# A graph network in one kernel: the first layer aggregates the 128-wide input rows and projects the mean, and degrees are inverted once

## The chip, the core and the metric

The kernel runs on one core of a Trainium2 chip. The metric is the device time of one execution in microseconds (us). TensorE multiplies, VectorE, ScalarE and GpSimd do elementwise work, and SyncE issues most transfers. The engines meet only at semaphores.

## What is computed

The input is x (3125 nodes of 128 features) and a list of 103,125 edges, sorted by destination. Three layers of a mixture of experts run over mean-aggregated neighbours. Cut to what matters (weights of the layer l; 8 experts, 4 weak and 4 strong; the best 2 of a node are used):

```python
z = max(layernorm(x), 0)                                  # 128 wide
deg = clip(segment_sum(ones, dst), 1)
h = z @ W_in + b_in                                       # 256 wide
for l in range(3):
    agg = segment_sum(h[src], dst) / deg
    logits = concat([h, agg]) @ router_W[l] + router_b[l]
    gates = softmax(top_k(logits, 2))
    weak = relu(agg @ weak_W[l] + weak_b[l])
    strong = relu(agg @ strong_W1[l] + strong_b1[l]) @ strong_W2[l] + strong_b2[l]
    h = h + sigmoid(h @ conf_W[l] + conf_b[l]) * (gates over experts)
out = x + h @ W_out + b_out
```

## The kernel before

Nodes lie in NB = 25 blocks of P = 128. The work runs in four stages, each a block of programs, one program per engine, written out by hand. The order on an engine is that of the code.

**Start and collecting (L157 to L788).** x is normalised (`normalise`), transposed, multiplied by W_in (`project`), and the state h (256 wide) is kept as two fp32r halves, `h_parts` = hi and lo (`first_state`, `parts_of_block`), with its own part of layer 0's logits (`transpose_block`, `logits_of_block`, `keep_logits`). At the same time the edge list becomes an adjacency matrix of counts in DRAM (`at_scratch`, 25 pieces of 128 x 3200 fp16). 16 groups of 16 destinations are one body. SyncE fetches the edges of a body's first 8 groups and GpSimd (`fetch`) those of the other 8. VectorE makes keys of them (`keys`), GpSimd their squares (`src_keys`), TensorE turns these (`turn_keys`, twice a body) and forms distances, ScalarE makes one-hots of the sources (`hots`), VectorE one-hots of the destinations (`one_hots`, 5 a group), and TensorE multiplies the two (`window`). GpSimd squares a body's keys one body ahead of the windows that use them. `one_hots` may run 4 groups ahead of `window`. Per block of 128 destinations TensorE also adds up degrees (`degrees`), and VectorE clips and inverts them (`reciprocal_degree`, `rdeg`).

**The layers (L1013 to L1867).** `layers` runs `phase_a`, `phase_b`, `phase_c` in a loop over layers 0 and 1, and the first two once more for layer 2.
- Phase A: for each block of 128 destinations, SyncE loads a piece (800 KB, two buffers `at_in_sb`), ScalarE makes fp32r of it in 5 parts (`convert`), and TensorE multiplies it by all 25 blocks of `h_parts`, 512 columns (hi and lo together), in one PSUM bank (`aggregate`, L1774). VectorE adds the halves and multiplies by `rdeg` (`mean`, L1551 and L1553). Inside the next block's 25 matmuls TensorE transposes the mean (L1746) and forms its logits (L1754). VectorE picks the experts (`choose`, to `member`) and places the rows (`place`). GpSimd scatters each row twice to its experts' slots in DRAM (`scatter`, L1329) and waits until both have landed before the next block. 20 of the 25 blocks also split a piece of the experts' weights (`weights`).
- Phase B: the experts over units of 256 rows, in three fp32r products of hi and lo. GpSimd scatters the results (L1357). The results' buffer `y_sb` lies over `at_in_sb`.
- Phase C: SyncE fetches a block's first result, GpSimd adds the second to it by an accumulating transfer (`add_results`, L988), and VectorE adds both to h (`combine`, L998 and L1003). ScalarE keeps the new hi (L1507), VectorE the new lo (`lower`, L1715), TensorE transposes h for the next layer's logits (L142, L149). The first loads of the next phase A (`load_first`) are issued behind the first four fetches of C.

**The last stage (L1872 on)** combines once more and multiplies by W_out.

## Time and profile before

| | us |
|---|---|
| median of 3 runs (1617.05 to 1620.61) | 1618.55 |
| the profiled execution | 1615.73 |
| its span | 1614.1 |

| stage | from, us | to, us |
|---|---|---|
| start, then collecting | 0 | 355.48 |
| phase A of layer 0, first to last mean | 385.76 | 549.13 |
| phase C of layer 0, first to last combine | 732.41 | 784.35 |
| phase A of layer 1, first to last mean | 803.16 | 963.84 |
| phase C of layer 1, first to last combine | 1131.07 | 1182.80 |
| phase A of layer 2, first to last mean | 1198.40 | 1358.07 |

The profile is of one execution. A row of its timeline has the start, the duration, the engine with its line, the operation with its tiles and shapes, and in brackets the idle time before it and what ended it. TensorE's ends are modelled, and its rows can overlap. The granted clock of TensorE is 1.00 for 2.4 GHz and 0.50 for 1.2 GHz.

### The profile page before, as it was taken

Reading aid. Unit: us, or ns where it says so; the run is one execution under the profiler, and the core shown is the slowest. Engines: PE = TensorE matmul, PEld = TensorE weight load, DVE = VectorE, ACT = ScalarE, POOL = GpSimd, SP = SyncE. Lnnn points to the kernel's source line nnn. Section 1 sums busy time; section 2 is a strip of 40 time slices with the busy share of each in tenths; the row PEclk is TensorE's granted clock in tenths of the full one; section 3 lists DMA queues with packets and bytes.
Section 4 is the critical chain, followed back from the end, with each engine's and each line's share of the span. In section 5 each row is a group of like instructions: output and inputs, shape, how many; then the busy total and the mean of one; then the engine's idle time right before and its main releaser. Section 6 shows DMA issues by size and latency. Waiting matters only on the chain. (4 is left out here: it accounts for less than half of the span.)

```text
span 1614.1 us, 43478 instructions
## 1 busy us (share of the span) xinstructions
PE 1286.1 (80%) x7809; PEld 1001.4 (62%) x7809; DVE 952.6 (59%) x3966; ACT 953.2 (59%) x2177; POOL 573.0 (35%) x684
## 2 busy tenths in 40 slices
PE   4898999976999668965699995695579996679636
PEld 4644444435777458964577774595567775579524
DVE  7798999962666555544366655553536666455334
ACT  3677777764666367853466654674456663567501
POOL 5366455002222243233122233624312322442322
PEclk8899999997999889985699997998569998899855
DMA  2055576564655243226456533523745662442265
GB/s 71 6 153 156 158 198 196 168 210 161 201 200 202 85 140 88 86 62 147 121 168 202 202 125 115 157 66 94 141 127 189 209 203 83 138 117 77 59 136 107
DMA packets 142379, 222.96 MB, mean 138 GB/s; under 512 B 32391, under 2 KB 110239, under 8 KB 142280
## 3 DMA queue, kind: packets, MB, share of 16 engines
q1 hardware_dynamic: 110872, 167.02, 35.0%
q0 software_dynamic: 31408, 54.84, 12.2%
q8 instruction: 35, 0.57, 0.1%
q14 instruction: 64, 0.52, 0.1%
HBM read 130.48 MB, written 96.12 MB: 140 GB/s over the span
## 5 line engine op out<-in xcount | busy, mean ns | idle before, releaser
L1774 PE MATMUL bank<-h_parts,shared 128*128 128x512 f32 x1875 | 491.3, 410 | 28.1 <-ACT shared L1385 28.0
L1774 PEld LDWEIGHTS bank<-h_parts,shared 128*128 128x128 f32 x1875 | 341.6, 191 | 95.5 <-issue 28.6
L1357 POOL DMA_INDIRECT token_results<-at_in_sb,dest x192 | 188.0, 979 | 287.4 <-ACT at_in_sb L1463 254.7
L1329 POOL DMA_INDIRECT slot_inputs<-phase_buffer,slot_now x150 | 147.3, 982 | 386.5 <-DVEq L1607 270.0
L1385 ACT ACTIVATE shared<-at_in_sb 128x640 fp32r<-128x640 f16 x375 | 242.6, 725 | 12.6 <-issue 6.3
L618 DVE TENSOR_SCALAR oh_m<-iota_m,key_m 128x400 f16<-128x400 f16 x980 | 234.7, 317 | 1.6 <-issue 1.1
L716 PE MATMUL bank<-oh_m,oh_s 128*128 128x400 f16 x980 | 198.4, 333 | 22.5 <-DVE oh_m L618 10.5
L716 PEld LDWEIGHTS bank<-oh_m,oh_s 128*128 128x128 f16 x980 | 85.2, 97 | 114.4 <-issue 67.2
L142 PE MATMUL bank<-identf,h_new 128*128 128x128 f32 x200 | 62.4, 412 | 111.8 <-DVE h_new L1003 111.4
L493 ACT ACTIVATE oh_s<-bank 128x512 f16<-128x512 f32 x250 | 143.9, 597 | 0.9 <-PE bank L730 0.5
L480 ACT ACTIVATE piece<-bank 128x400 f16<-128x400 f32 x196 | 99.3, 506 | 66.1 <-PE bank L716 52.3
L1801 PE MATMUL bank<-identf,hT 128*128 128x128 f32 x360 | 67.1, 289 | 85.7 <-ACT hT L1455 84.5
L1399 ACT ACTIVATE phase_buffer<-bank 128x256 f32<-128x256 f32 x75 | 28.9, 386 | 177.3 <-PE bank L1746 177.3
L436 POOL DMA_DIRECT2D ed<-in_edges x96 | 114.1, 1193 | 40.9 <-issue 40.9
L1843 PE MATMUL bank<-w_hi,shared 128*128 128x256 f32 x608 | 117.8, 291 | 1.9
L1825 PE MATMUL bank<-shared,w_hi 128*128 128x256 f32 x608 | 112.2, 287 | 6.7 <-DVE shared L1664 6.7
L142 PEld LDWEIGHTS bank<-identf,h_new 128*128 128x128 f32 x200 | 33.4, 202 | 122.8 <-DVE h_new L1003 117.1
L1687 DVE TENSOR_TENSOR shared<-phase_buffer,shared 128x256 fp32r<-128x256 f32 x152 | 64.7, 426 | 76.0 <-ACT shared L1482 76.0
L1463 ACT ACTIVATE at_in_sb<-at_in_sb,phase_buffer x174 | 82.9, 504 | 40.2 <-DVE at_in_sb L1669 36.7
L1664 DVE TENSOR_TENSOR shared<-bank,shared 128x256 fp32r<-128x256 f32 x180 | 72.9, 423 | 54.4 <-ACT shared L1448 49.8
L1455 ACT ACTIVATE hT<-phase_buffer 128x512 f32 (+1 forms) x93 | 58.7, 631 | 72.6 <-DMA phase_buffer<-slot_inputs 37.4
L1801 PEld LDWEIGHTS bank<-identf,hT 128*128 128x128 f32 x360 | 41.1, 146 | 95.6 <-issue 95.5
(199 smaller groups left out, 2469.2 us busy)
## 6 DMA issues: line engine op xcount, KB each, us to landing
at_in_sb<-at_scratch SPq DMA_DIRECT2D x75, 800.0 KB, 4.8
slot_inputs<-fill SPq DMA_DIRECT2D x24, 1161.0 KB, 8.5
phase_buffer<-slot_inputs SPq DMA_DIRECT2D x96, 258.0 KB, 2.9
at_scratch<-piece SPq DMA_DIRECT2D x25, 800.0 KB, 3.8
stage<-in_pieces SPq DMA_DIRECT2D x60, 256.0 KB
phase_buffer<-token_results SPq DMA_DIRECT2D x48, 128.0 KB, 2.5
phase_buffer<-token_results POOLq DMA_DIRECT2D x48, 128.0 KB, 3.5
token_results<-at_in_sb,dest POOLq DMA_INDIRECT x192
```

Of the source, the lines that this page charges most:

```text
L436: pool.dma_start(ed[:, par, g * CH:(g + 1) * CH, :], edges[bass.ds(first, CAP), :].rearrange("(p k) two -> p k two", k=CH)).then_inc(ed_in ...
L480: nc.scalar.activation(piece[:, slot, :, (gi % GP) * WIN:(gi % GP + 1) * WIN], bank[gi % 4][:, 0:MW].rearrange("p (s d) -> p s d", d=WIN), ...
L493: nc.scalar.activation(oh_s[:, half, GRP * g:GRP * (g + 1)].rearrange("p c n -> p (c n)"), bank[6 + g % 2][:], ACT.Relu).then_inc(hot_s_re ...
L618: last = nc.vector.tensor_scalar(oh_m[:, gi % HOTS, c], iota_m[:], key_m[:, par, s:s + 1], None, ALU.is_equal)
L716: last = nc.tensor.matmul(bank[gi % 4][:, 0:MW], oh_s[:, half, gi * CH + c], oh_m[:, gi % HOTS, c], start=(c == 0), stop=(c == CH - 1))
L1329: nc.gpsimd.indirect_dma_start(out=slot_x[:], out_offset=bass.IndirectOffsetOnAxis(ap=slot_now[:, v % 2, k:k + 1], axis=0), in_=agg_out[:, ...
L1357: nc.gpsimd.indirect_dma_start(out=results[:], out_offset=bass.IndirectOffsetOnAxis(ap=dest[:, q, s:s + 1], axis=0), in_=y_sb[:, q, s], in ...
L1385: last = nc.scalar.activation(at_r[:, u].rearrange("p s d -> p (s d)")[:, cols], at[:, cols], ACT.Copy)
L1774: last = nc.tensor.matmul(bank[u][:, 0:2 * H], at_r[:, slot, s, :], h_parts[:, s].rearrange("p k f -> p (k f)"), start=(a + s == 0), stop= ...
L1801: last = nc.tensor.transpose(bank[x_bank[s]][:, k * P:(k + 1) * P], x_now[:, s, k * P:(k + 1) * P], identf[:])
L1825: last = nc.tensor.matmul(bank[unit_bank[f]][:, 0:TOK], w[:, NWEAK + KH * (e - NWEAK) + k, f * P:(f + 1) * P], a[:, k].rearrange("p s n -> ...
L1843: last = nc.tensor.matmul(bank[3 + s][:, 0:H], a[:, f, s * P:(s + 1) * P], w[:, q, cols], start=(f + j == 0), stop=(f == KF - 1 and j == 2))
```

## The change

In layer 0 the neighbours' mean is taken over z (128 wide), and W_in is applied to the mean, since both are linear. A node without edges gets no b_in, for which `has_edge` = min(degree, 1) stands.

1. At the start z is kept as two fp32r halves of 128 columns (`z_parts`, in the memory of `h_parts`). Layer 0's logits come from the transposed z with a product of W_in and the router (`wr_sb`, made once by `input_routes` from transposed W_in and b_in). State, its projection, transposes and logits leave this stage. `gidx` has 196 columns instead of 980.
2. GpSimd's order at the start: edges of body 0, then the tables, key squares of body 0, edges of bodies 1 and 2, key squares of body 1.
3. Degrees are only copied per block (`keep_degree`). Clipping and inverting is done once for all at the end of collecting.
4. Phase A of layer 0: 25 matmuls of 256 columns per block; the mean of z (`mean_input`); one transpose of 128 columns; logits through `wr_sb` and a projection by W_in (`logits_and_mean`), and behind `choose` the projected mean with b_in on VectorE (`mean_projected`). Ahead of the first block 25 small additions complete the logits with b_in's part.
5. Phase C of layer 0 makes the first state itself: halves joined (`join_z`), transposed (`turn_z`), kept (`keep_z`), and b_in and the projection put in PSUM (`first_state`), where `combine` takes it. This phase is unrolled.
6. `y_sb` gets memory of its own (over `stage`), and `load_first` of the next layer is issued at the end of phase B's row loads. The loop over layers is written out.

```diff
-                counted((iota_m, [[1, MW]], 1, 0), (expert_no, [[1, NE]], 0, 0), (region_0, [[REGION, NE]], 0, 0),
-                        (gidx, [[1, GROUPS], [0, CH]], 0, 0))
-                pool.drain().then_inc(s_tables, 1)
+                counted((gidx, [[1, GROUPS]], 0, 0))
+                pool.drain().then_inc(s_gidx, 1)
...
-                for par in range(2):
-                    fetch(par, par)
-                with pool.Fori(0, BODIES // 2 - 1) as i:
+                fetch(0, 0)
+                nc.gpsimd.memset(key_k[:], 0.0)
+                nc.gpsimd.memset(keyT[:], 1.0)
+                counted((iota_m, [[1, MW]], 1, 0), (expert_no, [[1, NE]], 0, 0), (region_0, [[REGION, NE]], 0, 0))
+                pool.drain().then_inc(s_tables, 1)
+                pool.wait_ge(keys_ready, 3)
+                src_keys(0, SLOTS)
+                fetch(1, 1)
+                fetch(2, 0)
+                turn(0, 1)
+                with pool.Fori(1, BODIES // 2 - 1) as i:
...
+                def z_parts(b):
+
+                    nc.vector.tensor_scalar(z_all[:, b, 0:P], x_all[:, b, :], 0.0, None, ALU.max)
                     dve.drain()
-                    parts_of_block(dve, b, b % 2)
+                    nc.vector.scalar_tensor_tensor(z_all[:, b, P:2 * P], x_all[:, b, :], 0.0, z_all[:, b, 0:P],
+                                                   ALU.max, ALU.subtract)
...
+                def keep_degree(k, slot):
                     dve.wait_ge(deg_done, k + 3)
-                    nc.vector.tensor_scalar(rdeg[:, bass.ds(k, 1)], bank[4 + slot][:, 0:1], 1.0, None, ALU.max)
-                    dve.drain()
-                    nc.vector.reciprocal(rdeg[:, bass.ds(k, 1)], rdeg[:, bass.ds(k, 1)]).then_inc(rdeg_ready, 1)
+                    nc.vector.tensor_copy(rdeg[:, bass.ds(k, 1)], bank[4 + slot][:, 0:1]).then_inc(rdeg_ready, 1)
...
+                nc.vector.tensor_scalar(has_edge[:], rdeg[:], 1.0, None, ALU.min)
+                nc.vector.tensor_scalar(rdeg[:], rdeg[:], 1.0, None, ALU.max)
+                dve.drain()
+                nc.vector.reciprocal(rdeg[:], rdeg[:])
...
+                def first_logits(b):
+                    pe.wait_ge(zT_ready, b + 1)
+                    nc.tensor.matmul(bank[2][:, b * NE1:(b + 1) * NE1], h0[:, b % 2], wr_sb[:, 0], start=True, stop=True
+                                     ).then_inc(first_done, 1)
...
-        def combine(dve, y_got, l, b, v, i, rows=P, between=None):
-
-            n = NB * (l + 1) + b
+        def combine(dve, y_got, l, b, v, i, rows=P, between=None, first=None):
+
+            n = NB * l + b
             R = slice(0, rows)
             hold(dve, hT_done, n + 1)
-            hi, lo = (t[R, bass.ds(b, 1)].rearrange("p o f -> p (o f)") for t in (h_hi, h_lo))
-            nc.vector.tensor_tensor(h_new[R, v % 2], hi, lo, ALU.add)
+            if first is None:
+                hi, lo = (t[R, bass.ds(b, 1)].rearrange("p o f -> p (o f)") for t in (h_hi, h_lo))
+                nc.vector.tensor_tensor(h_new[R, v % 2], hi, lo, ALU.add)
             if between is not None:
                 between()
             dve.drain()
+            if first is not None:
+                hold(dve, first, b + 1)
             hold(dve, summed[v], got_count(l, v, i))
-            nc.vector.tensor_tensor(h_new[R, v % 2], h_new[R, v % 2], y_got[R, v], ALU.add).then_inc(new_ready, 1)
+            old = h_new[R, v % 2] if first is None else bank[v % 2][R, 0:H]
+            nc.vector.tensor_tensor(h_new[R, v % 2], old, y_got[R, v], ALU.add).then_inc(new_ready, 1)
             return dve.drain()
...
-            y_sb = at_in_sb[:].rearrange("p u s d -> p (u s d)")[:, 0:4 * YRING * H].bitcast(F32).rearrange(
-                "p (u s f) -> p u s f", u=YRING, s=2)
+            stage_f = sb2("stage", [P, 2 * YRING * H], F32)
+            stage = stage_f[:, 0:4 * H].rearrange("p (u f) -> p u f", u=2)
+            y_sb = stage_f[:].rearrange("p (u s f) -> p u s f", u=YRING, s=2)
...
-                with eng.Fori(0, LAYERS - 1) as l:
+                for l in range(LAYERS - 1):
...
+                    if not last:
+                        load_first(l + 1)
...
-                    for v in range(GOT):
-                        fetch_block(sp, y_got, l, v, v, P)
+                    fetch_results(sp, y_got, l)
                     every_quad_sent()
-                    load_first(l + 1)
-                    with sp.Fori(1, (NB - 1) // GOT) as i:
-                        for v in range(GOT):
-                            fetch_block(sp, y_got, l, GOT * i + v, v, P)
-                    fetch_block(sp, y_got, l, NB - 1, 0, LROWS)
...
+                    def keep_z(b):
+                        act.wait_ge(z_turned, b + 1)
+                        nc.scalar.activation(zT_now[:, b % 2], bank[2 + b % 2][:, 0:P], ACT.Copy).then_inc(zT_kept, 1)
...
+                        for b in range(NB):
+                            nc.vector.scalar_tensor_tensor(h_logits[:, b], wr_sb[:, 3], has_edge[:, b:b + 1], h_logits[:, b],
+                                                           ALU.mult, ALU.add)
+                        dve.drain()
...
+                    def mean_input(b, u):
+
+                        n = NB * l + b
+                        hold(dve, agg_done, n + 3)
+                        hold(dve, agg_free, n + 1)
+                        nc.vector.tensor_scalar(mz_hi[:], bank[u][:, 0:P], rdeg[:, bass.ds(b, 1)], None, ALU.mult)
+                        dve.drain()
+                        nc.vector.scalar_tensor_tensor(mz[:], bank[u][:, P:2 * P], rdeg[:, bass.ds(b, 1)], mz_hi[:],
+                                                       ALU.mult, ALU.add).then_inc(mz_ready, 1)
+
+                    def mean_projected(b, u):
+                        n = NB * l + b
+                        hold(dve, mp_done, n + 1)
+                        mean_of = agg_out[:, bass.ds(b % AGG, 1), 0, 0:H].rearrange("p o f -> p (o f)")
+                        nc.vector.scalar_tensor_tensor(mean_of, b_in_sb[:], has_edge[:, bass.ds(b, 1)], bank[6 + u][:, 0:H],
                                                        ALU.mult, ALU.add).then_inc(agg_ready, 1)
...
+                        if l == 0:
+                            mean_input(b, u)
+                        else:
+                            mean(b, u)
                         if q is not None:
                             weights(u, q)
                         if end != 0:
                             place(b - 1, 1 - u)
                         choose(b, end == NB - 1)
+                        if l == 0:
+                            mean_projected(b, u)
...
+                    def join_z(b):
+
+                        if b >= 2:
+                            dve.wait_ge(z_turned, b - 1)
+                        nc.vector.tensor_tensor(z_now[:, b % 2], z_all[:, b, 0:P], z_all[:, b, P:2 * P], ALU.add
+                                                ).then_inc(z_joined, 1)
+
+                    def between(b, u):
+                        lower(b - 1, u)
+                        if l == 0 and b + 3 < NB:
+                            join_z(b + 3)
...
+                    def transpose_input(b, u):
+                        n = NB * l + b
+                        pe.wait_ge(mz_ready, n + 3)
+                        hold(pe, aT_ready, n + 1)
+                        nc.tensor.transpose(bank[2 + u][:, 0:P], mz[:], identf[:]).then_inc(aT_done, 1)
+
+                    def logits_and_mean(b, u):
+                        n = NB * l + b
+                        hold(pe, aT_ready, n + 3)
+                        hold(pe, lg_taken, n + 1)
+                        nc.tensor.matmul(bank[4][:, 0:NE1], aT[:, u, 0], wr_sb[:, 1], start=True, stop=True).then_inc(lg_done, 1)
+                        hold(pe, agg_ready, n + 1)
+                        nc.tensor.matmul(bank[6 + u][:, 0:H], aT[:, u, 0], w_in_sb[:], start=True, stop=True).then_inc(mp_done, 1)
+
+                    width = 2 * P if l == 0 else 2 * H
+                    turn_mean, to_logits = (transpose_input, logits_and_mean) if l == 0 else (transpose_mean, logits)
...
-                                elif a == 0 and s == 6 and end != 0:
-                                    transpose_mean(b - 1, 1 - u)
-                                elif a == 0 and s == 12 and end != 0:
-                                    logits(b - 1, 1 - u)
+                                elif a == 0 and s == (8 if l == 0 else 6) and end != 0:
+                                    turn_mean(b - 1, 1 - u)
+                                elif a == 0 and s == (17 if l == 0 else 12) and end != 0:
+                                    to_logits(b - 1, 1 - u)
...
+                    def turn_z(b):
+                        pe.wait_ge(z_joined, b + 1)
+                        if b >= 2:
+                            pe.wait_ge(zT_kept, b - 1)
+                        nc.tensor.transpose(bank[2 + b % 2][:, 0:P], z_now[:, b % 2], identf[:]).then_inc(z_turned, 1)
+
+                    def first_state(b):
+
+                        pe.wait_ge(zT_kept, b + 1)
+                        if b >= 2:
+                            pe.wait_ge(new_ready, b - 1)
+                        at = bank[b % 2][:, 0:H]
+                        nc.tensor.matmul(at, identf[:], b_in_sb[:], start=True, stop=False)
+                        nc.tensor.matmul(at, zT_now[:, b % 2], w_in_sb[:], start=False, stop=True).then_inc(first_projected, 1)
+
                     def step(b, u):
-                        n = NB * (l + 1) + b
+                        n = NB * l + b
                         transpose_block(pe, n, u, bank[6 + u][:, 0:H])
-                        logits_of_block(pe, n - 1, 1 - u, l + 1, bank[5 - u][:, 0:NE1])
-
-                    transpose_block(pe, NB * (l + 1), 0, bank[6][:, 0:H])
-                    with pe.Fori(0, TRIPS) as i:
-                        for k in range(2):
-                            step(2 * i + 1 + k, 1 - k)
-                    logits_of_block(pe, NB * (l + 2) - 1, 0, l + 1, bank[4][:, 0:NE1])
+                        if l == 0 and b + 2 < NB:
+                            first_state(b + 2)
+                        if l == 0 and b + 3 < NB:
+                            turn_z(b + 3)
+                        if not isinstance(b, int) or b > 0:
+                            logits_of_block(pe, n - 1, 1 - u, l + 1, bank[5 - u][:, 0:NE1])
```

GpSimd at the start. `ed` are edges, `gidx` the group numbers, `key_k` and `key_sq` the keys and squares. Before, all tables stand ahead of the edges:

```order
L410 MEMSET vtotal 128x1
L411 MEMSET key_k 128x480
L412 MEMSET keyT 128x256
L350 IOTA iota_m 128x400
L350 IOTA expert_no 128x8
L350 IOTA region 128x8
L350 IOTA gidx 128x980
L435 TENSOR_LOAD start_row
L435 ISA x2
L436 ISA
L436 DMA ed<-in_edges 128x10
```

And now, from the small iota on; the left out rows are the first eight transfers:

```order
L354 IOTA gidx 128x196
L436 TENSOR_LOAD start_row
...
L437 DMA ed<-in_edges 128x10
L451 MEMSET key_k 128x480
L452 MEMSET keyT 128x256
L354 IOTA iota_m 128x400
L354 IOTA expert_no 128x8
L354 IOTA region 128x8
L423 CAST key_k<-src_k 128x40 x4
L426 TENSOR_TENSOR key_sq<-key_k 128x80 x2
L430 TENSOR_TENSOR key_k<-key_sq 128x40 x2
L436 TENSOR_LOAD start_row
```

The tables and body 0's squares stand behind body 0's edges, and the edges of body 1, which followed at once, stand behind the squares.

VectorE in phase A of layer 0, from the middle of `choose` of one block to the mean of the next. `phase_buffer` holds the mean. Before:

```order
L1568 TENSOR_TENSOR dz<-top 128x1
L1570 CAST idx_f<-idx 128x2
L1571 ISA
L1571 COPY phase_buffer<-token_no 128x2
L1574 TENSOR_TENSOR hots<-expert_no,idx_f 128x16
L1580 TENSOR_TENSOR member<-hots 128x8
L108 ISA
L108 REGISTER_ALU
L1551 ISA
L1551 TENSOR_SCALAR phase_buffer<-bank,rdeg 128x256
L1553 SCALAR_TENSOR_TENSOR phase_buffer<-bank,rdeg,phase_buffer 128x256
```

And now:

```order
L1638 CAST idx_f<-idx 128x2
L1639 COPY phase_buffer<-token_no 128x2
L1642 TENSOR_TENSOR hots<-expert_no,idx_f 128x16
L1648 TENSOR_TENSOR member<-hots 128x8
L1621 SCALAR_TENSOR_TENSOR phase_buffer<-b_in_sb,has_edge,bank 128x256
L1215 UNCONDITIONAL_BRANCH
L1215 ISA
L113 REGISTER_ALU
L1612 ISA
L1612 TENSOR_SCALAR phase_buffer<-bank,rdeg 128x128
L1614 SCALAR_TENSOR_TENSOR phase_buffer<-bank,rdeg,phase_buffer 128x128
```

Between `member` and the next mean there is one operation of 256 columns more, and the two of the mean have 128 columns.

TensorE in phase C of layer 0; `h_new` is the combined state, `bank` PSUM. Before:

```order
L142 MATMUL bank<-identf,h_new 128x128 x2
L146 REGISTER_ALU
L149 ISA
L149 MATMUL bank<-route_sb,hT 128x9
L149 ISA
L149 MATMUL bank<-route_sb,hT 128x9
L139 ISA
L142 MATMUL bank<-identf,h_new 128x128 x2
```

And now, where `phase_buffer` holds z and its transpose:

```order
L140 MATMUL bank<-identf,h_new 128x128 x2
L1973 MATMUL bank<-b_in_sb,identf 128x256
L1974 MATMUL bank<-w_in_sb,phase_buffer 128x256
L1965 MATMUL bank<-identf,phase_buffer 128x128
L147 MATMUL bank<-route_sb,hT 128x9 x2
L140 MATMUL bank<-identf,h_new 128x128 x2
```

Between a block's transposes and the logits of the block before stand two products of 256 columns and a transpose for the blocks to come.

## Rows read from the trace of the kernel before

**Rows 1.** a table of stretches: busy us, (xinstructions), granted clock, DMA share, GB/s

```profile
455.43:475.46 20.03, 20.03 (x103) 15.61 (x100) 12.81 (x70) 13.64 (x27) 5.89 (x6) 1.00 0.60 202
735.00:784.00 49.00, 31.54 (x138) 28.27 (x138) 27.68 (x69) 22.36 (x68) 18.40 (x21) 0.50 0.61 112
1000.00:1040.00 40.00, 27.06 (x199) 23.88 (x200) 22.06 (x61) 26.05 (x63) 23.96 (x25) 1.00 0.55 162
32.00:36.00 4.00, 4.00 (x18) 3.62 (x19) 3.54 (x11) 2.28 (x9) 1.96 (x4) 0.50 0.12 7
```

**Rows 2.** the timeline of the start: start us, us, engine, line, operation, [idle <-releaser]

```profile
26.70 3.84 POOL L350 IOTA gidx<- 128x980 f32 x1
29.59 35.85 SPq L299 DMA_DIRECT2D ed<-in_edges  x24
...
49.82 0.20 DVE L595 TENSOR_SCALAR src_hi<-ed 128x80 int32<-128x80 int32 x1
...
55.11 0.65 PE L723 MATMUL bank<-identf,key_k 128*120 128x128 f32 x2 [4.84 <-POOLq L430]
...
75.54 13.09 DVE L618 TENSOR_SCALAR oh_m<-iota_m,key_m 128x400 f16<-128x400 f16 x55
79.23 13.33 POOL L436 DMA_DIRECT2D ed<-in_edges  x8 [1.46 <-issue]
80.91 0.27 PE L723 MATMUL bank<-identf,key_k 128*120 128x128 f32 x1
```

**Rows 3.** the timeline of VectorE, one degree in collecting

```profile
88.91 0.16 DVE L624 TENSOR_SCALAR rdeg<-bank 128x1 f32<-128x1 f32 x1 [0.28 <-PE bank L739]
```

**Rows 4.** the timeline of VectorE, one block of A of layer 0

```profile
455.43 0.48 DVE L1551 TENSOR_SCALAR phase_buffer<-bank,rdeg 128x256 f32<-128x256 f32 x1 [1.35 <-PE bank L1774]
...
456.39 0.69 DVE L1543 TENSOR_TENSOR w_lo<-stage,w_hi 128x512 f32 x1
...
462.10 0.48 DVE L1551 TENSOR_SCALAR phase_buffer<-bank,rdeg 128x256 f32<-128x256 f32 x1 [1.14 <-PE bank L1774]
```

**Rows 5.** the timeline of TensorE in B, strong experts, 256-column matmuls

```profile
641.06 0.40 PE L1843 MATMUL bank<-w_hi,shared 128*128 128x256 f32 x2
...
641.42 0.40 PE L1843 MATMUL bank<-w_hi,shared 128*128 128x256 f32 x2
```

**Rows 6.** the timeline of GpSimd, last scatters of A of layer 0

```profile
554.17 0.98 POOL L1329 DMA_INDIRECT slot_inputs<-phase_buffer,slot_now  x1 [0.30 <-issue]
...
558.06 0.98 POOL L1329 DMA_INDIRECT slot_inputs<-phase_buffer,slot_now  x1 [2.91 <-issue]
```

**Rows 7.** the timeline of VectorE, first and last mean of A of layer 0

```profile
385.76 0.48 DVE L1551 TENSOR_SCALAR phase_buffer<-bank,rdeg 128x256 f32<-128x256 f32 x1 [0.48 <-issue]
...
549.13 0.48 DVE L1551 TENSOR_SCALAR phase_buffer<-bank,rdeg 128x256 f32<-128x256 f32 x1 [1.39 <-PE bank L1774]
```

**Rows 8.** C of layer 0: timeline, landings, page part 6; TensorE at the start

```profile
732.41 0.42 DVE L1003 TENSOR_TENSOR h_new<-h_new,phase_buffer 128x256 f32<-128x256 f32 x1 [15.29 <-DMA phase_buffer<-token_results]
...
784.35 0.42 DVE L1003 TENSOR_TENSOR h_new<-h_new,phase_buffer 53x256 f32<-53x256 f32 x1 [0.32 <-DMA phase_buffer<-token_results]
...
DMA to landing us min/median/max: 6.0/7.5/7.9
...
phase_buffer<-token_results POOLq DMA_DIRECT2D x48, 128.0 KB, 3.5
...
37.75 1.06 PE L706 MATMUL bank<-w_in_sb,h 128*128 128x256 f32 x2
38.60 0.63 PE L142 MATMUL bank<-identf,h_new 128*128 128x128 f32 x2
```

**Rows 9.** the timeline of VectorE, first means of layers 1 and 2

```profile
803.16 0.48 DVE L1551 TENSOR_SCALAR phase_buffer<-bank,rdeg 128x256 f32<-128x256 f32 x1 [9.06 <-PE bank L1774]
...
1182.80 0.42 DVE L1003 TENSOR_TENSOR h_new<-h_new,phase_buffer 53x256 f32<-53x256 f32 x1 [1.00 <-DMA phase_buffer<-token_results]
...
1198.40 0.48 DVE L1551 TENSOR_SCALAR phase_buffer<-bank,rdeg 128x256 f32<-128x256 f32 x1 [9.17 <-PE bank L1774]
```

247 lines of the change are left out of this document (144 added, 103 removed).

## The prediction, made before the changed kernel was run

> **What bounds the kernel now.** I read the table of stretches first, then the timeline at the joints between stages. The kernel runs collecting (to 355 us), then three layers, each with aggregation (A), experts (B) and, between layers, combining (C). [Rows 1] show how different these are. In three blocks of layer 0's A TensorE is busy all 20.03 us at the full clock, VectorE 12.81 and ScalarE 13.64 (4.55 a block), DMA share 0.60: TensorE bounds A, at 6.68 us a block ([rows 4], 455.43 to 462.10). In C TensorE is at the lower clock (0.50), busy 31.54 of 49 us, and a chain VectorE, ScalarE, VectorE sets the pace. The start is one line of handovers [rows 2]: edges land, VectorE makes keys (49.82), GpSimd makes their squares, TensorE turns them (55.11, after 4.84 us idle). One-hots flow from 75.54. In collecting VectorE and TensorE are both nearly always busy and pace each other.
>
> **Part 1, the start.** SyncE's 24 edge transfers take 35.85 us, 1.50 each, from 29.59 [rows 2]; the eighth leaves at 40.1 and I take it as landed at 42. VectorE now has three narrow operations a block and no wait for TensorE, so it is through 17 blocks before that: its keys move from 49.82 to about 42.2. GpSimd's half is in time, as the 3.84 us iota in front of it is cut to a fifth and the rest goes behind its first eight transfers. From keys to turned keys 5.3 us, so TensorE turns at 47.5 instead of 55.11, and only ten distance groups remain before the first window (about 54.5).
> But the second body's edges from GpSimd (and its keys) now stand behind the first key squares. Eight at 1.25 us or so from 49 land at 60, keys end at 62.3, and the third group of one-hots starts there instead of at 75.54: 13 us early. Behind them GpSimd also has the third body's eight transfers. Beside one-hots eight took 13.33 us (79.23), so the squares that TensorE needs in the middle of block 0 (turned at 80.91 before) come at 76 to 78. Here a new wait takes back over half of the gain: TensorE goes on 3.5 to 5 us earlier, with VectorE up to four groups ahead of it, which yields 1 to 2.7 us more. Take **-6.0**; bounds -3 (no lead used) and -12 (GpSimd not slowed).
> The row of 13.33 us for eight says what stepping beside one-hots costs GpSimd. The Trainium skill (GPSIMD Engine Reference, Specifications) has the SBUF interfaces shared with VectorE, with contention against its two-port modes. By that rule the eight transfers put forward would be slow only while one-hots run, and since these stop after four groups, GpSimd would be done about 2 us earlier than by the row: -8 for this part instead of -6.
>
> **Part 2, degrees.** Maximum and reciprocal, 0.16 each with a drain between [rows 3], keep VectorE for 0.31 us a block; a copy without drain leaves 0.08, so 0.23 x 24 = 5.5 us of VectorE. Every second block VectorE waits about 1 us for TensorE's degrees, and that cover eats its saving. I take half or less, -2.5, bounds 0 and -5.5. The three operations and one drain at the end cost 0.2: **-2.3**.
>
> **Part 3, A of layer 0.** Matmuls drop from 512 to 256 columns. [Rows 5] show 256-column fp32r matmuls at the full clock: three in 0.36 us, 0.12 each with their weights (641.06 to 641.42). Twenty-five give 3.0 us; with the transpose, the narrow logits, the projection (256 columns in fp32, 0.85 at the lower clock by [rows 8], so 0.43) and the ranks TensorE needs about 4.3 us. It stops being the bound. What is late next is VectorE, which goes through one block in order: 6.67 us from mean to mean less 1.14 of waiting for TensorE is 5.53 (455.43 to 462.10, [rows 4]). The mean is 128 wide now: 0.26 less. A new operation, the projected mean (256 wide from PSUM, 0.48 in its row, 0.40 in the way), stands behind choose: 5.7 us a block, 5.1 in the blocks without weights (the row of 0.69 at 456.39, 0.6 in the way). ScalarE stays below at 4.55. GpSimd's scatter has a floor of its own: two issues of 0.98, 0.30 between, and 2.91 until the rows have landed: 5.2 us ([rows 6]). So 20 x 5.7 + 4 x 5.2 = 134.8 us from the first mean to the last, against 163.4 (385.76 to 549.13, [rows 7]): -28.6. Ahead of the first mean stand 25 small additions to the logits, which nothing hides, as VectorE is released late and TensorE then waits for its mean: at a little over half the 0.16 of [rows 3], 2.3 us. The last block has the projection in its tail, +0.3. **-26.0.** Bounds: 5.2 us in all blocks (-36), and 6.2 (-12), if loads of the same 800 KB at a higher rate than share 0.60 lengthen landings by 1 us.
>
> **Part 4, C of layer 0.** Before: 24 steps from 732.41 to 784.35, 51.9 us, 2.16 each. The sum of the two halves of h leaves VectorE, but it stood in the shadow of ScalarE's copy; join_z goes into the chain, +0.2, about what the unrolled loop gives back. TensorE gets far more: two fp32 products of 256 columns (0.85 each at the lower clock, 37.75 to 38.60, [rows 8]) and a transpose 0.2, with 0.4 + 0.7 of old work: 3.06 us at 1.2 GHz, over the 2.16 of the chain; 1.55 at 2.4 GHz. It starts low as now [rows 1]. I let six blocks pass until it rises (in the first stage TensorE worked from 28 to 41 us at the lower clock, from 32 to 36 without a gap, [rows 1]): 6 x 3.06 + 18 x 2.15 = 57.1, +5.2. The loads of the next layer's first two blocks move into B. They started at 726.9, in the middle of the first four accumulates, which took 6.0 to 7.9 us to land ([rows 8]) where 3.5 is usual; the first combine then comes 2.3 earlier and the second another 0.9. In B the last scatters may wait for those loads, but GpSimd is busy with empty scatters until 725 anyway, which covers 3 us. -3.2. Together **+2.0**; bounds -7 (full clock throughout) and +18 (24 x 3.06).
>
> **Part 5, the other layers.** C of layer 1 has the same moved loads: **-3.2**, bounds 0 and -4. The loop over layers is gone. From the last combine to the first mean of A took 18.81 us through the branch back (784.35 to 803.16) and 15.60 without it (1182.80 to 1198.40, [rows 8, 9]): **-3.2**, bounds -1 and -4.
> That 3.2 us is a row's difference. The Trainium skill (Runtime: NRT & Kernel Launch, Instruction fetch mechanics) says that a taken branch outside the fetched window stalls on a fetch. By it unrolled code would also gain inside C, where a loop's end costs VectorE some 0.7 us in every fourth block, 4 us in all: C would be at -2 instead of +2, and the total 1576.
>
> **The sum.** -6.0 - 2.3 - 26.0 + 2.0 - 3.2 - 3.2 = -38.7 us. The profiled execution took 1615.73 with a span of 1614.1 and is 2.8 below the median of 1618.55. The sum taken from its span gives 1575.4, from the median 1579.9: I say **1580**. Experts and the last stage keep their times.
>
> **Rivals.**
> - *Landings bind A.* The scatter floor of 5.2 us already lies near 5.7; half of it is landing. With more load on the DMA engines it becomes 6.2: 24 x 6.2 = 148.8, that is 12 to 14 more: 1593. For it: share 0.60 now, 0.70 at 5.7 us a block. Against it: place waits only for the scatter before the last. Chance 0.14.
> - *C at the lower clock throughout.* TensorE would be the bound at 3.06 us: +16.3 on the forecast, 1596. For it: C is at 0.50 now. Against it: it would then never pause, and in the first stage the clock did rise. 0.13.
> - *VectorE is shorter than I think*, constants in place of registers: A at 5.3, start at -9: 1566 to 1570. 0.12.
> - *The start doesn't do what it says*: TensorE waits for the second squares until 81 as before. 1586, inside the forecast's own width (1570 to 1590); its chance of 0.08 is counted apart.
> - *Slower.* TensorE's pauses of over 1 us in each block of A let the clock fall to 1.2 GHz there and in C. A block then needs 25 x 0.21 + 1.6 = 6.9 us of TensorE: 24 x 6.9 + 2.6 = +5 on A instead of -26, +18 in C; with the rest at -14.7 this is +9 or 1628. It decides once nearly all of both stages run low. Against it: beside the weak experts (1000 to 1040, [rows 1]) TensorE is busy only 27.06 of 40 us, at the full clock. 0.03.
>
> The remaining 0.50 is the forecast. The range has to reach the two slow rivals and the short one: **1560 to 1602**. A measurement here tells about 0.2% (3.2 us) from no change. Faster 0.95; within it 0.02 (landings and low clock together); slower 0.03.
>
> **What would show it.** Right: one-hots of the third group near 62; a wait of TensorE for key squares in block 0; 5.5 to 5.9 us from mean to mean in layer 0 with TensorE idle ahead of its transpose and VectorE never; the first accumulates landing in 4 us; 15 to 16 us from the last combine to layer 1's first mean. Wrong: VectorE waiting for scatters or ScalarE for loads in A, TensorE busy at 0.50 through all of C, or experts slower because of the two loads.

## The result, and the profile after

The changed kernel takes 1577.34 us (median of 4 runs, 1568.09 to 1580.65), the kernel before 1618.78: a ratio of 0.9735, 95% interval 0.9691 to 0.9778. The forecast was 1580, in 1560 to 1602. Five more executions (`same_again`, below) had a median of 1572.78, beside 1621.31 of the kernel before. The profiled execution took 1568.09 us with a span of 1566.5; it is the shortest of the nine. Its difference of 47.6 us from the trace before lies between those of the two pairs of medians, 41.4 and 48.5.

Measured from mean to mean and combine to combine, as in the table of before, the difference lies here (negative is time saved; the first two lines together are the end of collecting, 355.48 to 342.95):

| stretch | before | after | difference | forecast |
|---|---|---|---|---|
| start, to the keys of body 2 | 95.36 | 85.99 | -9.4 | -6.0 |
| rest of collecting | 260.12 | 256.96 | -3.2 | -2.3 |
| to the first mean of A0 (A of layer 0) | 30.28 | 32.66 | +2.4 | +2.3 |
| A0, first to last mean | 163.37 | 138.78 | -24.6 | -28.6 |
| to the first combine of C0 | 183.28 | 183.78 | +0.5 | -2.9 |
| C0 | 51.94 | 52.55 | +0.6 | +5.2 |
| to the first mean of A1 | 18.81 | 14.42 | -4.4 | -3.2 |
| A1 | 160.68 | 157.82 | -2.9 | 0 |
| to the first combine of C1 | 167.23 | 165.16 | -2.1 | -3.2 |
| C1 | 51.73 | 49.71 | -2.0 | 0 |
| from there to the last combine | 424.65 | 422.12 | -2.5 | 0 |

The measured column adds up to -47.6, that of the forecast to its -38.7.

The timelines of the start, first VectorE's. They answer to [rows 2]:

```profile
42.95 0.20 DVE L600 TENSOR_SCALAR src_hi<-ed 128x80 int32<-128x80 int32 x1 [8.38 <-DMA ed<-in_edges]
...
50.02 2.44 DVE L624 TENSOR_SCALAR oh_m<-iota_m,key_m 128x400 f16<-128x400 f16 x10
59.93 8.46 DVE L624 TENSOR_SCALAR oh_m<-iota_m,key_m 128x400 f16<-128x400 f16 x35
```

GpSimd's:

```profile
57.36 0.54 POOL L437 DMA_DIRECT2D ed<-in_edges  x1 [0.96 <-issue]
...
65.57 0.54 POOL L437 DMA_DIRECT2D ed<-in_edges  x1 [0.62 <-issue]
...
93.41 7.93 POOL L437 DMA_DIRECT2D ed<-in_edges  x1 [0.93 <-issue]
```

TensorE's turns of keys:

```profile
49.59 0.66 PE L748 MATMUL bank<-identf,key_k 128*120 128x128 f32 x2
...
69.96 0.44 PE L748 MATMUL bank<-identf,key_k 128*120 128x128 f32 x1 [4.52 <-POOLq L431]
```

Keys start at 42.95 (forecast 42.2), the third group's one-hots at 59.93 instead of 75.54 (forecast 62), and then TensorE stands still for 4.52 us for the second squares, as said, but these come at 69.96, not at 76 to 78. The eight transfers from 57.36 to 65.57 take 1.17 each, from 59.93 on beside one-hots without a pause. The copy of a degree (91.75) starts the next one-hots 0.07 later.

Later in collecting seven transfers from 93.41 take 11.17 us, but not evenly. The first is held for 7.93 us, to 101.34, and the other six take 3.24 us together. VectorE's run of one-hots had ended at 101.23:

```profile
98.81 2.42 DVE L624 TENSOR_SCALAR oh_m<-iota_m,key_m 128x400 f16<-128x400 f16 x10
```

The eight of 13.33 us of the kernel before [rows 2] are of the same kind. The first was held to 88.75, where VectorE's run had ended at 88.63, and the DMA engines were idle meanwhile (the third row has the columns of [rows 1]; the share is 0.00 from 85 to 87 us):

```profile
79.23 9.52 POOL L436 DMA_DIRECT2D ed<-in_edges  x1 [1.46 <-issue]
85.75 2.88 DVE L618 TENSOR_SCALAR oh_m<-iota_m,key_m 128x400 f16<-128x400 f16 x12
85.00:87.00 2.00, 2.00 (x12) 1.00 (x12) 2.00 (x10) 1.86 (x4) 2.00 (x1) 1.00 0.00 0
```

So 13.33 us by eight is no rate: it is one held transfer and seven of 0.54 us.

The table of stretches, columns as in [rows 1]: two of the start, the middle of A0, and C0.

```profile
57.00:66.00 9.00, 8.25 (x33) 3.30 (x32) 7.66 (x36) 6.44 (x14) 4.24 (x8) 1.00 0.14 9
93.00:105.00 12.00, 10.00 (x76) 5.15 (x73) 9.39 (x42) 8.40 (x19) 11.17 (x7) 1.00 0.62 169
430.00:450.00 20.00, 14.92 (x112) 13.47 (x111) 14.93 (x86) 16.03 (x32) 6.14 (x7) 1.00 0.72 232
698.00:751.00 53.00, 42.46 (x254) 36.28 (x254) 25.00 (x70) 29.07 (x93) 18.87 (x22) 0.95 0.59 109
```

In A0 TensorE is no longer the bound: 14.92 of 20 us. In C0 the clock is at 0.95, not 0.50: it reads 0.50 up to 702.5 us, 4.3 us behind the first combine, and 1.00 from there. VectorE in A0, the additions and then one block (answers to [rows 4, 7]):

```profile
371.75 3.56 DVE L1586 SCALAR_TENSOR_TENSOR h_logits<-wr_sb,has_edge,h_logits 128x9 f32<-128x9 f32 x25
375.61 0.35 DVE L1612 TENSOR_SCALAR phase_buffer<-bank,rdeg 128x128 f32<-128x128 f32 x1 [0.31 <-issue]
```

```profile
439.55 0.48 DVE L1621 SCALAR_TENSOR_TENSOR phase_buffer<-b_in_sb,has_edge,bank 128x256 f32<-128x256 f32 x1
439.98 0.35 DVE L1612 TENSOR_SCALAR phase_buffer<-bank,rdeg 128x128 f32<-128x128 f32 x1
...
445.64 0.35 DVE L1612 TENSOR_SCALAR phase_buffer<-bank,rdeg 128x128 f32<-128x128 f32 x1
```

The wait of TensorE in A0 (engine, line waited for: us in total, times, longest):

```profile
PE bank L1867 <- DVE member L1648: 24.2, 20, 1.6
```

From mean to mean 5.66 us (439.98 to 445.64; forecast 5.7), the means without idle time in front, and TensorE waits for `member` in nearly every block: VectorE is the bound. The turn of the loop, every fourth block, takes 6.06 to 6.35, which TensorE's surplus hid before (6.76 beside 6.68); the forecast had left this out. And the last scatters:

```profile
515.99 0.98 POOL L1357 DMA_INDIRECT slot_inputs<-phase_buffer,slot_now  x1 [3.89 <-ACT phase_buffer L1433]
...
520.97 0.98 POOL L1357 DMA_INDIRECT slot_inputs<-phase_buffer,slot_now  x1 [2.72 <-issue]
...
525.94 1.00 POOL L1357 DMA_INDIRECT slot_inputs<-phase_buffer,slot_now  x1 [2.70 <-issue]
527.24 0.98 POOL L1357 DMA_INDIRECT slot_inputs<-phase_buffer,slot_now  x1 [0.31 <-issue]
```

GpSimd issues its last scatter 12.85 us after the last mean (514.39); before it was 10.22 (559.35 after 549.13). As the trace reads, the projected mean is the reason: it is ready only behind `choose`, half a block later than the old mean. At the third block from the end (515.99) GpSimd waits 3.89 us for ScalarE's copy of it, and the last two follow at the scatter's own floor, 5.0 us apart.

The stretch to the first combine of C0 hides what the moved loads gave. GpSimd's last scatter of B and the first combine, first before (the combine is in [rows 8]), then after:

```profile
724.45 0.98 POOL L1357 DMA_INDIRECT token_results<-at_in_sb,dest  x1 [0.41 <-issue]
```

```profile
693.06 0.98 POOL L1385 DMA_INDIRECT token_results<-stage,dest  x1 [0.39 <-issue]
698.17 0.42 DVE L1027 TENSOR_TENSOR h_new<-bank,phase_buffer 128x256 f32<-128x256 f32 x1 [11.49 <-DMA phase_buffer<-token_results]
```

From the end of the one to the start of the other it is 4.13 us instead of 6.98 (in layer 1: 3.90 instead of 6.70). The +0.5 of the stretch is +2.6 in the tail of A0, +0.7 in between, and -2.85 here.

### The profile page after: what moved, and what is told of

The parts are those of the page before. It is cut to its first block and busy times, and to the rows that moved or that the text cites. A ratio compares the mean times of both kernels' runs of the same rounds, so it can differ in the third digit from the quotient of the medians.

```text
span 1566.5 us, 42432 instructions
## 1 busy us (share of the span) xinstructions
PE 1223.1 (78%) x7779; PEld 966.3 (62%) x7779; DVE 934.5 (60%) x3971; ACT 947.8 (61%) x2154; POOL 557.9 (36%) x684
## 3 DMA queue, kind: packets, MB, share of 16 engines
q1 hardware_dynamic: 110872, 167.02, 37.4%
## 5 line engine op out<-in xcount | busy, mean ns | idle before, releaser
L1880 PE MATMUL bank<-h_parts,shared 128*128 128x512 f32 (+1 forms) x1875 | 423.7, 374 | 25.2 <-ACT shared L1413 25.2
L1880 PEld LDWEIGHTS bank<-h_parts,shared 128*128 128x128 f32 x1875 | 315.6, 195 | 69.6 <-issue 25.7
L1385 POOL DMA_INDIRECT token_results<-stage,dest x192 | 187.6, 977 | 288.1 <-ACT stage L1494 255.5
L437 POOL DMA_DIRECT2D ed<-in_edges x96 | 106.6, 1114 | 48.3 <-issue 48.3
L140 PE MATMUL bank<-identf,h_new 128*128 128x128 f32 x150 | 44.7, 395 | 86.6 <-DVE h_new L1027 86.5
L1428 ACT ACTIVATE phase_buffer<-bank 128x256 f32<-128x256 f32 (+1 forms) x75 | 26.2, 349 | 137.1 <-PE bank L1835 107.1
L1494 ACT ACTIVATE stage<-stage,phase_buffer x174 | 82.7, 503 | 39.6 <-DVE stage L1742 35.9
L1930 PEld LDWEIGHTS bank<-shared,w_hi 128*128 128x128 f32 x608 | 95.8, 196 | 8.6 <-issue 7.5
```

Source lines behind the costliest of these rows:

```text
L437: pool.dma_start(ed[:, par, g * CH:(g + 1) * CH, :], edges[bass.ds(first, CAP), :].rearrange("(p k) two -> p k two", k=CH)).then_inc(ed_in ...
L1385: nc.gpsimd.indirect_dma_start(out=results[:], out_offset=bass.IndirectOffsetOnAxis(ap=dest[:, q, s:s + 1], axis=0), in_=y_sb[:, q, s], in ...
L1880: last = nc.tensor.matmul(bank[u][:, 0:width], at_r[:, slot, s, :], z_all[:, s, 0:width], start=(a + s == 0), stop=(a == len(passes) - 1 a ...
L1930: last = nc.tensor.matmul(bank[unit_bank[f]][:, 0:TOK], w[:, NWEAK + KH * (e - NWEAK) + k, f * P:(f + 1) * P], a[:, k].rearrange("p s n -> ...
```

## The experiments

Twelve kernels were run beside the kernel before. Where an edit starts from the changed kernel, its stretches are compared with those of the two traces of that kernel.

**The same kernel again.** No edit.

> The changed kernel once more, nothing edited. Its first four executions spread from 1568.1 to 1580.7 us, 12.6 us, where the kernel before spread over 3.6; the profiled one was the shortest, with a span of 1566.5. If the spread sits in one stage (one theory: TensorE's clock in layer 0's stages, which now have pauses), a trace with a span of 1574 to 1579 shows that stage 8 to 12 us longer at a lower granted clock, and the others within 1 us. If it is spread out (the rival), every stage is some tenths of a per cent longer. Median expected 1577, ratio to the kernel before 0.974.

1572.78 us (1572.3 to 1573.77), ratio 0.9699 (0.9677 to 0.9721). Collecting ends at 343.24, A0 takes 138.10 and all other stretches are within 0.7 us (behind C1 1.3 longer), but for C0 with 55.56 (against 52.55) and the stretch ahead of it with 185.48. In C0 four steps take 3.09 to 3.44 us. The clock is at 0.70 from 725 to 742 us and at 0.50 from 731 to 740, where TensorE is busy all the time:

```profile
725.00:742.00 17.00, 14.77 (x68) 12.64 (x67) 6.24 (x19) 7.29 (x25) 6.14 (x8) 0.70 0.59 109
734.00:737.00 3.00, 3.00 (x12) 2.53 (x12) 1.05 (x3) 1.20 (x4) 0.88 (x1) 0.50 0.54 103
```

That is the 3.06 us a block that the forecast had for TensorE at 1.2 GHz, but for a few blocks in the middle. C0 is one place of the spread; the next runs showed more. No execution here was as long as the three slower ones of the first four (1575.61 to 1580.65), so what made those long has no trace of its own. Among the eleven traces with the changed A0 it takes 138.1 to 138.9 in seven, 139.8 and 140.6 in two with edits in A0, and 143.72 and 147.37 in `degrees` and `loop_form`, which edit nothing there.

**GpSimd's order at the start undone.**

```diff
                 fetch(0, 0)
+                fetch(1, 1)
...
                 pool.drain().then_inc(s_tables, 1)
-                pool.wait_ge(keys_ready, 3)
-                src_keys(0, SLOTS)
-                fetch(1, 1)
-                fetch(2, 0)
-                turn(0, 1)
-                with pool.Fori(1, BODIES // 2 - 1) as i:
+                with pool.Fori(0, BODIES // 2 - 1) as i:
```

> GpSimd's order of the kernel before at the start: edges of bodies 0 and 1, the tables, then the loop with key squares of body 0 and edges of body 2. All else as changed. Theory of the prediction: the order brings the start forward; without it the first key squares are 7 us later (51 instead of 44.2 us), TensorE turns them at 56.5 instead of 49.6, the end of collecting moves from 342.95 to 349 or so: +6. Rival, from the trace after: TensorE stands still at 65.4 to 69.96 us for the squares of body 1 anyway; in the old order these come at 67 to 70, as only eight transfers stand ahead of them, so TensorE is late at the first turn and not at the second, and the end of collecting moves by less than 1.5 us.

1572.87 us (1566.49 to 1578.88), ratio 0.9711 (0.9682 to 0.9741). Collecting ends at 340.43 us, 2.5 to 2.8 sooner than with the new order. (In `all_four` and `without_mean_on_act`, below, which also have the old order, it ends at 341.05 and 342.64.) TensorE's turns of keys:

```profile
54.48 0.65 PE L744 MATMUL bank<-identf,key_k 128*120 128x128 f32 x2 [5.46 <-POOLq L431]
...
69.95 0.27 PE L744 MATMUL bank<-identf,key_k 128*120 128x128 f32 x1
```

The first turn is 4.9 us later, the second at the same time and without a wait. The rival holds, and more: the new order is worth nothing. As the traces read, and no run takes it apart, the gain of the start is that VectorE is through its 25 blocks early and that the second body's keys do not stand behind the first windows.

**The form of the early transfers.**

```diff
-                fetch(1, 1)
-                fetch(2, 0)
-                turn(0, 1)
+                with pool.Fori(0, 1) as z:
+                    fetch(z + 1, 1)
+                    fetch(z + 2, 0)
+                    turn(z, 1)
```

> The changed kernel, with the sixteen transfers of bodies 1 and 2 and the second squares at the start in a loop of one turn, so that their addresses come from a register of the loop as in the rest of collecting. In the trace after, 24 transfers written out take 1.17 us each even beside one-hots (57.4 to 66.1 us), those in the loop 1.6 each (seven in 11.17 us from 93.41). Theory A, the form costs: sixteen take 26 us instead of 18.5, TensorE turns the second squares at 77 instead of 69.96 (the prediction had 76 to 78), and the end of collecting moves by +4 to +7 us. Theory B, contention with VectorE's one-hots costs: the form changes nothing, 69.96 stays, the end moves by less than 1 us.

1578.66 us (1569.7 to 1582.07), ratio 0.9719 (0.9682 to 0.9757). The transfers still take 1.17 us, the second turn comes at 70.30, collecting ends at 343.74. Theory A falls. Its total is long because of A0, 147.37 us, where VectorE's last operation ahead of a scatter waits until an older one has landed:

```profile
DVE slot_now L1675 <- POOLq L1363: 7.6, 6, 2.6
```

The landings that the first rival named are real, but bind only in some executions. From issue to landing a scatter of A0 took 3.8 us here, 3.6 in `degrees` and 3.0 in the first trace (medians); the clock in A0 was 0.95, 0.96 and 0.97, so the clock is not what tells them apart.

**Degrees inverted one by one.** `keep_degree` becomes maximum, drain and reciprocal again (`has_edge` is then made from the inverted degrees, so it comes out as 1/degree and scales b_in wrongly: up to the end of collecting the work is the one wanted, behind it the kernel runs on other values).

> Degrees clipped and inverted one by one again, as in the kernel before; only has_edge is made at the end. Prediction's step: 2.3 us. In the traces body by body the lead over the kernel before grows from 9.4 us at body 2 to 12.7 at the last. Theory: that growth is this step, so the end of collecting moves by +2.5 to +3.4 us. Rival: VectorE's wait for TensorE's degrees eats it, under 1 us, and the growth has another source.

1580.46 us (1578.59 to 1587.08), ratio 0.9758 (0.9726 to 0.979). Collecting ends at 345.81 against 342.95 to 343.74 in the five traces with this order at the start and no held transfer in it: +2.1 to +2.9. Shown, at the forecast's size (2.3).

**The projected mean on ScalarE.**

```diff
+                        nc.scalar.activation(agg_out[:, bass.ds(b % AGG, 1), :, 0:H].rearrange("p o k f -> p (o k) f"),
+                                             bank[6 + u][:, 0:H].unsqueeze(1).to_broadcast([P, 2, H]), ACT.Copy
+                                             ).then_inc(agg_ready, 1)
...
-                        if l == 0:
-                            mean_projected(b, u)
...
+                        nc.tensor.matmul(bank[6 + u][:, 0:H], identf[:], b_in_sb[:], start=True, stop=False)
```

b_in is added here for every node, also for one without edges.

> In layer 0's A the projected mean leaves VectorE: TensorE adds b_in by a product with the identity (for every node, has_edge is left out there; 0.43 us more a block), and ScalarE copies the mean from PSUM to both places in one operation of 512 elements instead of one of 256 (+0.2 a block). Theory, VectorE's order bounds A: 5.66 - 0.43 = 5.23 us a block with weights, 6.1 - 0.43 where the loop turns; first to last mean 138.1 to 138.9 becomes 129 (124 to 131), the end -9. Rival, the scatters bind (two issues, gap and landing took 5.0 in the last blocks of A): A stays above 133 and VectorE's slot_now waits for GpSimd in most blocks.

1579.87 us (1576.25 to 1589.32), ratio 0.9777 (0.9738 to 0.9817): no gain. The blocks that run freely take 5.40 to 5.54 us, but others 6.2 to 7.8, and A0 takes 140.58. The theory's 129 fell. VectorE waited 7.1 us for GpSimd's landings, six times, so the rival is in it, though not in most blocks. Its last scatter comes 17.36 us after the last mean.

**A lagged wait for the scatters.**

```diff
+                    def landed(b, par, turn):
+                        hold(pool, scattered[par], 32 * ((NB - EVEN if par else EVEN) * l + turn + 1))
+                        pool.sem_inc(agg_free, 1)
...
-                        hold(pool, scattered, 32 * (n + 1))
-                        pool.sem_inc(agg_free, 1)
+                        if before is not None:
+                            landed(b - 1, 1 - par, before)
```

> GpSimd waits for the landing of the scatters of the block before, not of the block just issued; two semaphores by turns. In the five traces of the changed phase A of layer 0, it lasts 138.8, 138.1, 138.9, 147.4 and 143.7 us from first to last mean, and in the two long ones landing takes 3.6 and 3.4 us in the middle instead of 2.9, and VectorE's slot_now waits 7.6 us for GpSimd. Theory: landing sets the long cases only. Then A0 is 136 to 139 in every trace, blocks of 7 to 8 us are gone, and the spread of the times falls from 12 us to under 6; the tail from the last mean to the first unit of B shrinks by 2. Rival, TensorE's clock sets the long cases: A0 still reaches 143 or more, with a granted clock under 0.95. In layers 1 and 2, where TensorE bounds A, less than 1 us changes.

1567.33 us (1565.02 to 1573.12), ratio 0.9676 (0.9648 to 0.9703). A0 takes 139.78 with no block above 6.45 us, VectorE's wait for GpSimd is gone from its list (as it is in the two later kernels with this wait), and the last scatter comes 11.73 us after the last mean (12.85 and 13.08). The spread is 8 us, not under 6. Its trace shows where part of that comes from, since collecting ended at 347.26. GpSimd at the start:

```profile
60.51 0.54 POOL L437 DMA_DIRECT2D ed<-in_edges  x1 [0.62 <-issue]
61.69 7.72 POOL L437 DMA_DIRECT2D ed<-in_edges  x4 [0.64 <-issue]
```

The last four transfers took 7.72 us instead of 4.7, beside VectorE's one-hots (59.43 to 67.69, 35 in a row): one was held to 67.80, and the other three took 1.61. TensorE then turned the second squares at 73.03 after 8.19 us of waiting. `loads_in_c` shows the same (four in 7.79 us, TensorE's turn at 73.94, collecting ends at 347.44), the other six traces with this order do not. So a held transfer as in the row of 13.33 us [rows 2] comes here too, in two traces of eight.

**Two orders on VectorE.**

```diff
-                        for b in range(NB):
-                            nc.vector.scalar_tensor_tensor(h_logits[:, b], wr_sb[:, 3], has_edge[:, b:b + 1], h_logits[:, b],
-                                                           ALU.mult, ALU.add)
+                        nc.vector.tensor_tensor(extra, wr_sb[:, 3].unsqueeze(1).to_broadcast([P, NB, NE1]),
+                                                has_edge[:].unsqueeze(2).to_broadcast([P, NB, NE1]), ALU.mult)
+                        dve.drain()
+                        nc.vector.tensor_tensor(h_logits[:], h_logits[:], extra, ALU.add)
...
+                        if l == 0 and b + 3 < NB:
+                            join_z(b + 3)
                         lower(b - 1, u)
-                        if l == 0 and b + 3 < NB:
-                            join_z(b + 3)
```

> Two edits in different stages. (1) The 25 small additions ahead of A of layer 0 (3.56 us in the trace) become two operations of 225 elements, about 0.7 us: from the end of collecting to the first mean 32.7 becomes 29.8. (2) In C of layer 0 join_z goes ahead of lower in VectorE's order, where VectorE waits for ScalarE's high part anyway. Theory, the chain VectorE, ScalarE, VectorE sets 2.05 us a block and join_z has 0.15 to 0.2 in it: steps fall to 1.90 and C0 by 3 to 4 us (from 51.3 to 55.6). Rival: TensorE or the accumulating transfers set the pace, steps stay at 2.05 or only move into the waits.

1571.2 us (1566.06 to 1572.18), ratio 0.9694 (0.9664 to 0.9724). To the first mean 30.56 us instead of 32.66 and 32.85: -2.2. In C0 undisturbed steps fall from 2.05 to 1.83 to 1.94, but C0 as a whole takes 53.95. VectorE's waits in C0, first of the changed kernel, then here:

```profile
DVE h_parts L1788 <- ACT h_parts L1538: 17.9, 24, 1.4
DVE h_new L1027 <- DMA phase_buffer<-token_results: 15.2, 6, 11.5
```

```profile
DVE h_new L1027 <- DMA phase_buffer<-token_results: 17.9, 9, 11.0
DVE h_parts L1790 <- ACT h_parts L1538: 7.6, 15, 1.4
```

The wait for ScalarE shrank by 10.3 us, and that for the accumulated results came 9 times instead of 6 and is 2.7 longer (3.2 without the first, of 11.5 and 11.0, which lies ahead of C0). So the chain did set 2.05, and C0's transfers are close behind it. The 3 to 4 us that C0 was to gain did not come; what it gains in the end is not settled by these, and the median (1571.2) is not told from that of the changed kernel run again (1572.78).

**All of it together**, with GpSimd's old order, **and the same without the mean on ScalarE.**

> The changed kernel with the mean kept by ScalarE, the lagged wait, the two orders, and GpSimd's old order at the start (which ended collecting 2.5 us sooner). Sum if all hold: -9 -2 -3 -3.5 -2.5 = -20 on 1573 to 1577: 1555, ratio to the kernel before 0.96. If ScalarE becomes the bound of A of layer 0 (4.9 us a block) or the landings still bind: 1563.

1560.35 us (1556.22 to 1563.17), ratio 0.9635 (0.9609 to 0.9662), 5 us above the sum of the parts.

> The four edits of before less the one on the projected mean: the changed kernel with the lagged wait, the two orders and GpSimd's old order at the start. In the trace with all four, A of layer 0 took 138.4 us as without any: blocks of 5.39 us stand beside blocks of 6.2 to 6.9, where ScalarE waits for a load (1.26 us) and TensorE then runs nine matmuls in 2.23 us instead of 1.38. Theory: at 5.4 us a block the loads bind and the mean on ScalarE gave nothing, so this kernel is as fast, 1558 to 1562, with A0 at 136 to 139. Rival: it did give its 3 to 6 us and another stretch took them, then this one is at 1565.

1562.59 us (1561.57 to 1566.37), ratio 0.9648 (0.963 to 0.9666), A0 138.16 (138.41 with the mean on ScalarE). Both beat the changed kernel, and the mean on ScalarE adds nothing that can be told in the total. It shortens the tail of A0 (the last scatter comes 9.56 us after the last mean instead of 11.67), but not A0. Why not, ScalarE and TensorE in `all_four` show, at a load and some 10 us behind it:

```profile
444.60 3.25 ACT L1418 ACTIVATE shared<-at_in_sb 128x640 fp32r<-128x640 f16 x5 [1.26 <-DMA at_in_sb<-at_scratch]
```

```profile
442.14 1.37 PE L1892 MATMUL bank<-h_parts,shared 128*128 128x256 f32 x9
...
454.43 2.23 PE L1892 MATMUL bank<-h_parts,shared 128*128 128x256 f32 x9
```

At 5.39 us a block the load of 800 KB has not landed when ScalarE wants it (1.26 us), and VectorE gets its block late. TensorE then waits 1.29 us for `member` (to 452.88), and runs its nine matmuls from 454.43 in 2.23 us instead of 1.37, at the lower clock (0.53 from 454.4 to 457 us). Blocks of 6.2 to 6.9 us pay for the short ones. That the late load is what starts this is read from the order of the rows; no run took it away.

**The moved loads undone.** `load_first` goes from the end of B's row loads back behind C's first four fetches.

> The changed kernel with the first two loads of the next A issued behind C's first four fetches again, as in the kernel before. The prediction's step had -3.2 us for each of the two places. Theory: the first combine of C0 and of C1 comes 2 to 3 us later (from the last mean of A: C1 165.1 becomes 167.2 to 168), the first accumulates land in 6 to 8 us again; from the last combine to the next first mean nothing changes (14.4 to 15.4). Together +4 to +6. Rival: the accumulates were slow for another reason (the last scatters of B beside them); then both stretches stay within 0.7 us and the moved loads gave nothing.

1581.96 us (1578.41 to 1590.73), ratio 0.9779 (0.9749 to 0.981). GpSimd's last scatter of B and the first combine of C0:

```profile
698.30 0.98 POOL L1389 DMA_INDIRECT token_results<-stage,dest  x1 [0.41 <-issue]
705.89 0.43 DVE L1027 TENSOR_TENSOR h_new<-bank,phase_buffer 128x256 f32<-128x256 f32 x1 [14.24 <-DMA phase_buffer<-token_results]
```

From the end of the one to the other it is 6.61 us, and 6.67 in layer 1, as in the kernel before (6.98 and 6.70); all ten traces with the loads moved have 3.81 to 4.13 in both layers. So the moved loads give 2.5 to 2.9 us in each layer here, and the rival falls. The second combine of C1 comes another 0.7 sooner with them (2.15 behind the first, 2.86 here). In the longer stretches this is hard to see: to the first combine of C1 it is 167.02 us instead of 165.16 and 164.98, but `two_orders`, which has the loads moved, takes 167.09. 4 us of the total are the held transfer at the start named above.

**The kernel before with its loop over layers written out**, and nothing else.

```diff
-                with eng.Fori(0, LAYERS - 1) as l:
+                for l in range(LAYERS - 1):
```

> The kernel before with the loop over layers 0 and 1 written out, and nothing else. The prediction's step: -3.2 us, from the last combine of C0 to the first mean of A1 (18.81 becomes 15.6). The changed kernel also gained 2.0 us within C1 (51.73 to 49.7), 2.9 in A1 (160.68 to 157.8) and 1.85 in A2 (159.67 to 157.8), which was forecast as nothing. Theory: writing out also removes the registers of the layer from the waits, so C1 falls by 2 and A1 by 1, but A2, which was written out before, stays at 159.7: total -6 to -7. Rival: A1 and A2 gained from another part (memory places or transfers), then both stay at 160.7 and 159.7.

1608.6 us (1602.98 to 1609.88), ratio 0.9928 (0.9909 to 0.9948): -11.5 us, over three times the forecast's term. VectorE from C0 to A1, before and here:

```profile
793.32 0.17 DVE L1532 COPY next_slot<-region 128x8 f32<-128x8 f32 x1 [7.37 <-issue]
```

```profile
780.95 0.17 DVE L1532 COPY next_slot<-region 128x8 f32<-128x8 f32 x1 [2.95 <-POOLq L960]
...
790.09 0.48 DVE L1551 TENSOR_SCALAR phase_buffer<-bank,rdeg 128x256 f32<-128x256 f32 x1 [8.57 <-PE bank L1774]
```

From the last combine to A1's first mean it is 13.70 us (18.81), 5.1 less: the 7.37 us of issue ahead of the next layer's first row are gone, and 2.95 us of waiting for GpSimd stand there. A0 is 3.7 shorter, of which 2.7 is its first block (9.26 before, 6.52 here; granted clock from 386 to 400 us 0.76 before, 1.00 here), A1 1.05, C1 0.6, where 2 were expected. A2 stays at 159.61. So the loop's own part that the trace shows is some 6.7 us; that the first block's 2.7 belong to it is not shown, as it took 7.86 in `places`, which keeps the loop. The Trainium skill (Runtime: NRT & Kernel Launch, Instruction fetch mechanics) names a taken branch outside the fetched pages as a stall; the 7.37 us at the join fit that, though no row tells a fetch from other costs, and a join without the branch takes less also than [rows 8, 9] had said.

**Places in memory.** The kernel before, with `has_edge`, `w_in_sb`, `b_in_sb` and `wr_sb` placed as in the changed one.

> The kernel before, with the four small tiles that the change keeps through the layers (has_edge, w_in_sb, b_in_sb, wr_sb, 2.3 KB of a partition) put where it has them; two of them are not used. Nothing else is edited. It moves all tiles behind them in memory by as much. In A of layers 1 and 2 one matmul of aggregate takes 396 ns in the kernel before, also with its loop written out, and 389 in the changed one, which makes 6.57 us a block of 6.66 and 1.85 us in A2 alone. Theory: the place of shared (the matmuls' weights) does it, so 389 ns appear here, A2 goes from 159.67 to 157.8 and the total falls by 4 to 6 us. Rival: another part of the change does it (the larger stage tile, the order of transposes), 396 ns and 159.7 stay, the total within 1.5 us of the kernel before.

1609.8 us (1607.03 to 1612.06), ratio 0.9944 (0.9927 to 0.9961). One matmul of `aggregate` (least, median, most ns), of the kernel before and here, in A2:

```profile
L1774 PE MATMUL bank<-h_parts,shared x189: 389/396/482, 1249.7 to 1299.7; 128*128 128x512 f32 x189
```

```profile
L1776 PE MATMUL bank<-h_parts,shared x230: 387/389/487, 1239.7 to 1299.8; 128*128 128x512 f32 x115
```

389 ns instead of 396, A2 157.81 instead of 159.67: A2 of the changed kernel to a hundredth. A1 takes 159.35 instead of 160.68. The rival falls: 1.85 us of A2 come from where the tiles happen to lie. The median falls by 9 us, more than the 4 to 6 expected, and the rest of that was not taken apart. Which tile's place it is was not tried, so that it is the place of `shared` is not shown.

## Why the prediction was right, and where it was not

The total (1577.34 against 1580, and 1572.78 in the five further executions) and the mechanism hold: A0 carries the gain, VectorE is its new bound, TensorE idles ahead of `member`. But the steps missed on both sides. In the traces the stretches for which the sum had a term come to -40.2 us against its -38.7, since the misses cancelled, and that is luck. On top come 7.4 us in A1, in C1 and behind it, for which the sum had nothing.

- *Start* (-6.0): -9.4. The step that failed is "Beside one-hots eight took 13.33 us": the eight in question took 9.4. The row was taken as a rate, but it is one transfer that was held for 9.52 us until VectorE's one-hots paused, and seven of 0.54. In two traces of eight one was held in this place as well, with TensorE's turn at 73 to 74 (forecast 76 to 78), and that costs 4 us. That GpSimd's new order was a help is wrong: undone, collecting ends 0.3 to 3.3 us sooner. The estimate of -8 worked from the Trainium skill (GPSIMD Engine Reference, Specifications) was nearer, but in six traces not for its reason: the transfers ran at 1.17 us beside one-hots too, and the rule would have had them slow there. Where a transfer was held it came free with the end of the one-hots, as that estimate had it. What decides whether one is held stays open; the load on the DMA engines does not (share 0.00 in the kernel before while one was).
- *Degrees* (-2.3): 2.1 to 2.9. Right.
- *A0* (-26.0 with additions and tail): the block with weights is right (5.66 for 5.7), so are the additions (+2.4 for 2.3). Missed: the turn of the loop, which shows once VectorE is the bound (5 x 0.4 = 2.0), the first block (6.33, at a clock of 0.53 from 375 to 382 us), and the tail, 12.85 - 10.22 = 2.6 where +0.3 stood. Together with the additions -19.6 instead of -26.0. Some of that is not the algebra's: without any of it A0 took 159.65 in `flat_before` and 160.66 in `places` instead of 163.37, most of it in the first block.
- *C0* (+5.2): +0.6, and -0.7 to +3.9 in six further traces that edit nothing there. The term of six blocks at the lower clock was mis-sized. The clock rose 4.3 us behind the first combine, in the second step; steps two and three took 2.7, most from the fourth on 2.05. With the moved loads this part comes to -2.2 where the forecast had +2.0. The prediction's other figure for it, -2 with the loop's turns gone, was nearer: the step of 2.54 to 2.67 us in every fourth block of the kernel before is no longer there.
- *Moved loads* (-3.2 in each layer): right. 2.85 and 2.8 us up to the first combine, and 0.8 more up to the second in both layers. In layer 0 the longer tail of A0 hides it.
- *Loop over layers* (-3.2): mis-sized. It is 5 us at the join in `flat_before` (-4.4 in the first trace of the changed kernel), and 11.5 in the median of a kernel in which nothing else was changed. Part of C1's -2.0 and of A1's -2.9 belong to it.
- *Not in the sum*: the places in memory, 1.85 us in A2 and 1.3 in A1.
- *Rivals*: landings made VectorE wait in A0 for 3.9 us (`degrees`), 7.6 (`loop_form`) and 7.1 (`mean_on_act`), with A0 at 143.7, 147.4 and 140.6 us (the rival's 148.8 was for all blocks), and not at all in the three traces with the lagged wait. Low clock in C0 came for four blocks in two traces. Neither decided a total alone. With the held transfer at the start, and the tail of A0 (12.85 to 16.88 us to the last scatter), they are the four places in which traces that edit nothing in the stretch differed by 3 us or more, and so the likely source of the changed kernel's spread of 12 us.

## What to carry to other kernels

When a new engine becomes the bound, everything that its predecessor hid is on the path: the turns of its loop, its issue time, the tail behind its last block. Price these with the block, and look at what stands next behind it (here loads, landings and the clock), since taking 0.4 us from the bound may give nothing. Look inside a row that stands for several transfers before it is used as a rate. And time the bycatch of a change apart: writing out a loop and moving tiles gave 11.5 and 9 us to the kernel before, each by itself, without any of the algebra; what they give together was not run.

## What the hardware showed that was not expected

- An fp32r matmul of 512 columns takes 389 or 396 ns by where its tiles lie, 2.3 KB apart.
- A transfer of GpSimd can be held until VectorE's unbroken run of one-hots ends: 9.52 us (free 0.12 us behind the run) in the kernel before, 7.93 (0.11 behind) in the changed one, and at the start in two of eight traces (four in 7.72 us instead of 4.7). The Trainium skill (DMA: Bandwidth & Descriptors, SWDGE vs HWDGE vs iDMA) has GpSimd locked out of its descriptor rings while VectorE is in a two-port mode. The place of the stall and its end agree, though no row shows the mode of the one-hots; why six traces with the same one-hots have none there stays open.
- TensorE's clock falls within A0 and C0 for a block or a few after waits (1.29 us for `member` ahead of the nine matmuls of 2.23 us in `all_four`; in `same_again` TensorE was busy for 1.76 of 3 us from 728 to 731, and the clock was 0.50 from 731 to 740), and differently from one execution to the next.
